# Three Gelu expert layers on one core: token-stationary down projections replaced by weight-stationary ones in two column halves

## The chip, the cores and the metric

The kernel runs on one core of one Trainium2 chip. The metric is device time in microseconds (us) of a whole execution. Engine names are those of the profile: PE is TensorE (PEld its weight loads), DVE is VectorE, ACT is ScalarE, POOL is GpSimd, SP is the engine that only issues transfers.

## The reference

A four-stage network on x of shape (4, 32, 32, 64): 4096 tokens of 64 channels. Each stage has a convolution-like part and a mixture-of-experts part. Stages 0, 1 and 2 use Gelu experts and differ in the number of experts E, the inner width and in how the gates are made (token router, one router row per image, graph attention):

```python
# stage 0: E = 8, inner width 256; stage 1: E = 8, 128; stage 2: E = 4, 128
out = zeros_like(xf)                                   # xf: 4096 x 64
for e in range(E):
    h = gelu(xf @ W1[e] + b1[e], approximate=False)
    out = out + gates[:, e:e+1] * (h @ W2[e] + b2[e])  # two gates per token are nonzero
```

Stage 3 uses Silu-gated experts with inner width 684 and is not touched by the change except for renumbered semaphores.

## The kernel before

One program, five engine streams, ordered by semaphores alone. 128 partitions hold tokens; a tile is 128 tokens x 64 channels, 32 tiles in all, handled in NG = 8 groups of GT = 4 tiles (512 tokens). `MOES` lists (experts, rows per chunk, chunks per expert): L0F = (8, 128, 2), L1F = (8, 128, 1), L2F = (4, 128, 1). A chunk is 128 inner values of one expert. The document calls the three layers L0, L1 and L2 and the Silu layer L3.

`experts(m)` exists once per engine, and each is a hardware loop of four turns with two groups in a turn:

- PE, `project_up` (matmul at line 1393): for each chunk two float16 matmuls (high and low part of the weights), 128 x 128 weights stationary, 512 tokens moving, into PSUM bank `ps[0]` or `ps[1]`.
- ACT (line 1133): Gelu with bias from PSUM to `hS` in float32, one 128x512 instruction per chunk.
- PE, `project_down` (line 1403), one expert behind: the *hidden values* are stationary. For each of 4 tiles and each chunk a float32 matmul loads 128 x 128 hidden values as weights and moves the 64 columns of the down weights `dn`; the result is tokens x channels in `ps[4]` or `ps[5]`. The profile shows a float32 matmul as two records, each with its own weight load.
- DVE, `combine` (lines 628 and 632): multiplies the expert's output by its gate into `comb`, and adds `comb` to the residual `X` (`Y` in L1).
- Once per group: DVE copies the group's gates (line 618), PE turns them (1411), ACT copies them to SBUF (1138), PE multiplies them with the biases b2 (1416), DVE adds that (622).

Beside L0 and L1 the DVE sorts edge keys for the graph of stage 2: `sort_segment` (five rounds per group, one each before the `combine` of experts 0 to 4) and `sort_list` (three rounds per group). Beside L2, POOL scales and splits the stage 3 weights in eight pieces (`cut`, lines 1624 to 1626): SP loads a piece (lines 452 and 455) into one of two slots in `hS`, POOL cuts it.

At the start SP issues 46 weight loads one after the other (line 403), 12 of them copies of b2 into `db`; DVE and POOL wait for all of them before stage 0's weights are prepared.

Of the kernel before, what the change touches and what calls it, by code (L numbers as in the profile page):

```python
# [33 lines left out]
P = 128  # L34
# [18 lines left out]
CHUNK0 = [NG * sum(e * f for e, _, f in MOES[:m]) for m in range(5)]  # L53
UNIT0 = [NG * sum(e for e, _, _ in MOES[:m]) for m in range(5)]
# [92 lines left out]
def build_program(nc, a, out):  # L147
# [8 lines left out]
    with ctx:  # L156
# [29 lines left out]
        gst = sb("gst", [P, GT * 8])  # L186
        gTs = sb("gTs", [GT * 8, P])
# [12 lines left out]
        db = [sb(f"db{m}", [GT * 8, GT, C]) for m in range(3)]  # L200
# [18 lines left out]
        gT3 = sb("gT3", [16, GN], F16)  # L219
        expsel = sb("expsel", [16, 8, P], F16)  # L220
# [29 lines left out]
        hid = keys[:, 0:4 * GN].rearrange("p (s n) -> p s n", s=4)  # L250
        hidp = hS[:].rearrange("p a n -> p (a n)").bitcast(F16).rearrange("p (a k n) -> p a k n", a=12, k=2)
# [22 lines left out]
        piece = hS[:, 3:12, :].rearrange("p a n -> p (a n)")[:, 0:2 * PIECE].rearrange("p (s n) -> p s n", s=2)  # L274
# [72 lines left out]
        bias_done = sem("bias_done")  # L347
        bias_read = sem("bias_read")
# [28 lines left out]
        RING1 = [sum_turned, gate_turned, gate_copied, bias_done, bias_read]  # L377

        W_LOADS = 46
        POOL_CONSTS = 23  # L380
# [9 lines left out]
        def _(sp):  # L390
# [33 lines left out]
            for m in range(3):  # L424
                e = MOES[m][0]
                for j in range(GT):
                    load(db[m][j * 8:j * 8 + e, j, :], a[f"db{m}"])
# [19 lines left out]
            for n in range(PIECES):  # L447
                if n >= 2:
                    sp.wait_ge(piece_cut, n - 1)
                if n < UP_PIECES:  # L450
                    for half in range(2):
                        sp.dma_start(piece[half * C:(half + 1) * C, n % 2], a["up3"][:, n * PIECE:(n + 1) * PIECE]).then_inc(piece_in[n % 2], 16)
                else:
                    k = n - UP_PIECES
                    sp.dma_start(piece[:, n % 2, 0:DN_PIECE], a["dn3"][:, k * DN_PIECE:(k + 1) * DN_PIECE]).then_inc(piece_in[n % 2], 32)
# [10 lines left out]
        def _(v):  # L466
# [145 lines left out]
            def experts(m, T, beside=None, beside_steps=0):  # L612

                E, KH, FC = MOES[m]

                def group(g):
                    v.wait_ge(gate_turned, g + (NG * m + 1))
                    st(v.tensor_copy(gst[:].rearrange("p (t e) -> p t e", t=GT), gate[:, bass.ds(g * GT, GT), :]))
                    tg = T[:, bass.ds(g * GT, GT), :]
                    v.sem_inc(gate_staged, 1)  # L620
                    v.wait_ge(bias_done, g + (NG * m + 2))
                    st(v.tensor_tensor(tg, tg, ps[7][:, 0:GT * C].rearrange("p (t c) -> p t c", t=GT), ALU.add))
                    v.sem_inc(bias_read, 1)

                    def combine(e):
                        u = g * E + (e + UNIT0[m])
                        v.wait_ge(down_done, u + 3)
                        v.tensor_tensor(comb[:, e % 2], ps[4 + e % 2][:, 0:GT * C].rearrange("p (t c) -> p t c", t=GT),  # L628
                                        bc(gst[:].rearrange("p (t e) -> p t e", t=GT)[:, :, e:e + 1], [P, GT, C]),
                                        ALU.mult).then_inc(comb_done, 1)  # L630
                        v.wait_ge(comb_done, u + 3)
                        st(v.tensor_tensor(tg, tg, comb[:, e % 2], ALU.add))

                    for e in range(E):
                        if beside:
                            beside(g, e)
                        combine(e)

                with v.Fori(0, NG // 2) as it:
                    st.enter(it, 2 * (E + 2 + beside_steps))  # L640
                    for half in range(2):
                        group(it * 2 + half)
                    st.leave(NG // 2)

            def experts3():
# [16 lines left out]
                def gate_output(g, e):  # L662
                    u = g * E + e
                    v.wait_ge(down_done, u + (UNIT0[3] + 3))
# [7 lines left out]
                def sum_output(g, e):  # L672
                    v.tensor_tensor(out_sum, out_sum, gated_out, ALU.add).then_inc(comb_done, 1)  # L673
                    v.wait_ge(comb_done, g * E + (e + UNIT0[3] + 3))

# [6 lines left out]
                def rest_of_group(g, last):  # L682

                    v.wait_ge(gate_turned, g + (NG * 3 + 1))
# [92 lines left out]
            experts(0, X, sort_segment, 2 * NEAR_ROUNDS + 2)  # L777
# [71 lines left out]
            experts(1, Y, sort_list, 2 * SHORT_ROUNDS + 1)  # L849
# [206 lines left out]
            answer("act")  # L1056
            for par in range(2):
# [37 lines left out]
        def _(s):  # L1095
# [26 lines left out]
            def experts(m):  # L1122
                E, KH, FC = MOES[m]

                def group(g):
                    for e in range(E):
                        for f in range(FC):
                            k = e * FC + f
                            n = g * (E * FC) + (k + CHUNK0[m])
                            s.wait_ge(hid_full, n + 3)  # L1130
                            if f == 0:
                                s.wait_ge(down_done, g * E + (e + UNIT0[m] + 1))
                            s.activation(hS[0:KH, (e % 2) * FC + f, :], ps[k % 2][0:KH, :], ACT.Gelu,  # L1133
                                         bias=ub[m][0:KH, k:k + 1], scale=UNSCALE).then_inc(hid_act, 1)
                        if e == 0:
                            s.wait_ge(gate_turned, g + (NG * m + 2))
                            s.wait_ge(bias_done, g + (NG * m + 1))
                            s.activation(gTs[:], ps[6][0:GT * 8, 0:P], ACT.Copy).then_inc(gate_copied, 1)

                with s.Fori(0, NG // 2) as it:  # L1140
                    for half in range(2):
                        group(it * 2 + half)

            def experts3():
                E, KH, FC = L3F

                def high(g, k):
                    e = k // FC
                    s.wait_ge(hid_made, g * (E * FC) + (k + 3))
                    if k % FC == 0:  # L1150
                        s.wait_ge(down_done, g * E + (e + UNIT0[3] + 1))
                    s.activation(hidp[:, k % (2 * FC), 0], hid[:, k % 4], ACT.Copy).then_inc(high_done, 1)  # L1152

                def copy_gates(g):
                    s.wait_ge(gate_turned, g + (NG * 3 + 2))
                    s.wait_ge(gates_spread, g * E + 2)
                    s.activation(gT3[:], ps[6][0:16, 0:GN // 2].bitcast(F16), ACT.Copy).then_inc(gate_copied, 1)

                def keep(g, e):
                    s.wait_ge(gates_spread, g * E + (e + 3))  # L1160
                    s.wait_ge(comb_done, g * E + (e + UNIT0[3] + 1))
                    s.activation(outg[:, e % 2], ps[7][:, :], ACT.Copy).then_inc(out_kept, 1)

                def gated(g, k):
                    n = g * (E * FC) + k
                    s.wait_ge(hid_full, n + (CHUNK0[3] + 3))
# [106 lines left out]
        def _(t):  # L1273
# [30 lines left out]
            def experts3():  # L1304
# [15 lines left out]
                def project_down(g, k):  # L1320
                    e, f = k // FC, k % FC
                    t.wait_ge(low_done[k % 2], g * (E * FC // 2) + (k // 2 + 3))
                    if f == 0:
                        t.wait_ge(comb_done, g * E + (e + UNIT0[3] + 1))
# [6 lines left out]
                def turn_gates(g):  # L1331
                    t.wait_ge(gate_staged, g + (NG * 3 + 1))
                    t.wait_ge(gate_copied, g + (NG * 3 + 1))
# [5 lines left out]
                def spread_gates(g, e):  # L1339
                    if e == 0:  # L1340
                        t.wait_ge(gate_copied, g + (NG * 3 + 2))
                    t.wait_ge(out_kept, g * E + (e + 2))
                    t.matmul(ps[7][:, :], expsel[:, e], gT3[:], start=True, stop=True).then_inc(gates_spread, 1)
# [449 lines left out]
```

## Time and profile before

| | us |
|---|---|
| median of 3 runs | 1996.68 |
| lowest and highest run | 1970.69, 2016.62 |
| the profiled execution | 1996.37 |
| its span, first to last instruction | 1994.9 |
| PE busy in the span | 1503.7 (75%) |
| DVE busy | 1427.2 (72%) |
| ACT busy | 804.1 (40%) |
| POOL busy | 758.9 (38%) |

Busy time is summed over the whole span; stages have different limits, so the shares say little about one stage. PE's busy time counts a matmul from start to modelled end, and successive matmuls overlap: the cost of one in a stream is the distance from its start to the next start. The clock granted to TensorE has two levels, shown as 0.5 (1.2 GHz) and 1.0 (2.4 GHz); a mean in between is a mixture in time.

### The profile page before, as it was taken

The page shows a single profiled execution, that of the slowest core. Times are in us where ns is not written, and L with a number is a line of the kernel's source. Part 1 is how long each engine was busy: PE and PEld are TensorE (multiplying, and loading weights), DVE is VectorE, ACT ScalarE, POOL GpSimd, SP SyncE. Part 2 cuts the span into 40 slices and gives each one's busy share as a digit, 9 for nine tenths or more (in the row PEclk, how much of TensorE's full clock was granted, in tenths as well). Part 3 has the DMA queues.
Part 4 walks back from the last instruction along what each step waited for, and adds up shares of the span by engine and source line. Part 5 has one row for each costly group of instructions (what it writes and reads, how often), then busy time and mean ns, then how long its engine had stood idle before and what let it go on. Part 6 is the DMA issues. An engine that isn't in the chain of part 4 may idle for free.

```text
span 1994.9 us, 26482 instructions
## 1 busy us (share of the span) xinstructions
PE 1503.7 (75%) x7250; PEld 886.0 (44%) x7250; DVE 1427.2 (72%) x2424; ACT 804.1 (40%) x1425; POOL 758.9 (38%) x606
## 2 busy tenths in 40 slices
PE   2127999348990499999999827725999999999997
PEld 1125777236760366656666515512333333333333
DVE  6995455766469676667666685478878878878787
ACT  3013444223332211121112012314877777777776
POOL 6940000100000377777777287000333333333333
PEclk8556899657575599989998955656999999999999
DMA  5000000000000000000011041000000000000000
GB/s 129 0 0 1 0 0 0 0 0 1 0 0 0 13 7 6 6 6 6 6 6 6 3 94 50 16 0 1 1 0 0 0 0 0 0 0 0 0 0 22
DMA packets 17114, 19.12 MB, mean 10 GB/s; under 512 B 11504, under 2 KB 14448, under 8 KB 16432
## 3 DMA queue, kind: packets, MB, share of 16 engines
q1 hardware_dynamic: 6832, 15.98, 3.1%
q0 software_dynamic: 10240, 2.64, 2.1%
q8 instruction: 19, 0.31, 0.1%
q14 instruction: 23, 0.19, 0.0%
HBM read 17.02 MB, written 1.57 MB: 9 GB/s over the span
## 4 chain that ended last, share of the span: by engine, by line
issue 34%; POOL 31%; PE 17%; DVE 13%; SPq 1%; ACT 1%; DMA 1%; PEld 0%; POOLq 0%; DVEq 0%; PEldq 0%; ACTq 0%
POOL hS L1705 11%; PE ps L1403 10%; POOL hS L1683 8%; POOL hS L1685 8%; PE ps L1393 4%; POOL hS L1624 2%; DVE hS L743 2%; DVE hS L741 1%; POOL arena L1626 1%; SPq L403 1%; PE ps L1500 1%; DVE lnvar L498 1%; DVE XC L495 1%; DVE lnsum L492 1%; PE ps L1416 1%
## 5 line engine op out<-in xcount | busy, mean ns | idle before, releaser
L1705 POOL TENSOR_TENSOR hS<-keys,hS 128x512 f16<-128x512 f32 x192 | 223.1, 1162 | 524.9 <-ACT hS L1152 524.9
L1316 PE MATMUL ps<-yT,arena 128*128 (+1 forms) x1536 | 397.9, 382 | 27.7 <-DVE keys L655 24.7
L655 DVE SCALAR_TENSOR_TENSOR keys<-ps,sil 128x512 f32<-128x512 f32 x384 | 264.7, 689 | 110.5 <-ACT sil L1168 86.7
L1403 PEld LDWEIGHTS ps<-dn,hS 128*128 128x128 f32 x1792 | 277.2, 233 | 45.0 <-issue 27.0
L1403 PE MATMUL ps<-dn,hS 128*128 128x64 f32 x1792 | 273.3, 314 | 4.0 <-DVE comb L628 3.2
L1168 ACT ACTIVATE sil<-ps 128x512 f32<-128x512 f32 x384 | 229.1, 597 | 116.4 <-PE ps L1316 83.2
L1533 PE MATMUL ps<-Y 128*128 128x128 bf16 x1024 | 258.2, 411 | 4.4 <-DVE Y L942 4.4
L1152 ACT ACTIVATE hS<-keys 128x512 f16<-128x512 f32 x384 | 239.0, 622 | 29.5 <-DVE keys L655 29.5
L1133 ACT ACTIVATE hS<-ps,ub 128x512 f32<-128x512 f32 x224 | 147.4, 685 | 237.0 <-PE ps L1393 235.8
L1316 PEld LDWEIGHTS ps<-yT,arena 128*128 128x128 f16 x1536 | 133.7, 98 | 238.1 <-issue 129.3
L1326 PE MATMUL ps<-hS,dn 128*128 128x512 f16 x768 | 228.7, 380 | 12.7 <-DVE farhi L673 11.6
L1541 PE MATMUL ps<-arena 128*128 128x320 f32 x640 | 212.3, 462 | 29.7 <-DVE arena L981 29.7
L1247 ACT ACTIVATE XC<-iotaP,hS 128x128 f32<-128x128 f32 x160 | 49.0, 389 | 376.2 <-DVE hS L961 376.2
L1683 POOL DMA_INDIRECT hS<-src_rows,hS x160 | 176.5, 1103 | 59.1 <-issue 48.5
L1533 PEld LDWEIGHTS ps<-Y 128*128 128x128 bf16 x1024 | 147.9, 146 | 104.3 <-issue 19.7
L1685 POOL DMA_INDIRECT hS<-dst_rows,hS x160 | 164.9, 1031 | 48.8 <-issue 48.8
L1541 PEld LDWEIGHTS ps<-arena 128*128 128x128 f32 x640 | 129.4, 206 | 83.6 <-DVE arena L981 38.6
L1393 PE MATMUL ps<-yT,up 128*128 x448 | 156.1, 460 | 2.3 <-ACT hS L1133 1.4
L628 DVE TENSOR_TENSOR comb<-ps,gst 128x256 f32<-128x256 f32 x160 | 67.9, 425 | 115.2 <-PE ps L1403 108.8
L981 DVE SCALAR_TENSOR_TENSOR arena<-iotaW,hS 128x640 f32<-128x640 f32 x160 | 139.0, 879 | 0.7
L942 DVE TENSOR_TENSOR Y<-iotaQ,farhi 128x1024 bf16<-128x1024 bf16 x128 | 88.1, 688 | 62.8 <-PE ps L1533 62.8
L660 DVE TENSOR_TENSOR hS<-keys,hS 128x512 f16<-128x512 f32 x192 | 130.8, 681 | 0.1
(318 smaller groups left out, 1580.2 us busy)
## 6 DMA issues: line engine op xcount, KB each, us to landing
hS<-in_up SPq DMA_DIRECT2D x12, 457.5 KB
hS<-src_rows,hS POOLq DMA_INDIRECT x160, 2.6
hS<-dst_rows,hS POOLq DMA_INDIRECT x160, 2.4
hS<-in_dn SPq DMA_DIRECT2D x2, 768.0 KB
X<-in_x SPq DMA_DIRECT2D x1, 1024.0 KB, 5.0
Y<-in_dst SPq DMA_DIRECT2D x1, 1024.0 KB, 6.8
ACC<-in_src SPq DMA_DIRECT2D x1, 1024.0 KB, 8.6
arena<-in_up SPq DMA_DIRECT2D x2, 512.0 KB
```

The source lines that it names most:

```text
L655: v.scalar_tensor_tensor(hid[:, k % 4], ps[2 + k % 2][:, :], UNSCALE * H_SCALE, sil[:, k % 2, :], ALU.mult, ALU.mult).then_inc(hid_made, 1)
L1152: s.activation(hidp[:, k % (2 * FC), 0], hid[:, k % 4], ACT.Copy).then_inc(high_done, 1)
L1168: s.activation(sil[:, k % 2], ps[k % 2][:, :], ACT.Silu, scale=UNSCALE).then_inc(sil_done, 1)
L1316: ins = t.matmul(ps[2 * q + k % 2][:, :], up3[:, part, at:at + P], yT[:, bass.ds(g * GN, GN)], start=(part == 0), stop=(part == 1))
L1326: ins = t.matmul(ps[4 + e % 2][:, :], dn3[:, k], hidp[:, k % (2 * FC), part], start=(f == 0 and part == 0), stop=(f == FC - 1 and part == 1))
L1393: ins = t.matmul(ps[2 * q + k % 2][0:KH, :], w[:, part, k * KH:(k + 1) * KH], x, start=(part == 0), stop=(part == 1))
L1403: ins = t.matmul(ps[4 + e % 2][:, j * C:(j + 1) * C], hS[0:KH, (e % 2) * FC + f, j * P:(j + 1) * P], dn[m][:, e * FC + f, :], start=(f == ...
L1533: ins = t.matmul(ps[5][:, 0:FAR_SIDE * FQ], high, low, start=False, stop=False, skip_group_check=True)
L1541: ins = t.matmul(ps[6 + k][:, 0:16 * MSG], onehot[:, half, c], spread[:, half, c, k * 16:(k + 1) * 16, :].rearrange("p w m -> p (w m)"), s ...
L1683: q.indirect_dma_start(gsrc[:, half, c], None, src_rows, bass.IndirectOffsetOnAxis(ap=ei[:, half, 0, c:c + 1].bitcast(U32), axis=0)).then_ ...
L1685: q.indirect_dma_start(gdst[:, half, c], None, dst_rows, bass.IndirectOffsetOnAxis(ap=ei[:, half, 1, c:c + 1].bitcast(U32), axis=0)).then_ ...
L1705: q.tensor_tensor(slot[:, 1], hid[:, k % 4], slot[:, 0], ALU.subtract).then_inc(low_done[1], 1)
```

## The change

Only the Gelu layers. Their engine streams are rewritten, and written out without the loop:

- A unit is now a *pair* of chunks (one expert in L0, two experts in L1 and L2): 64, 32 and 16 pairs.
- The gates are scaled, split into a high and a low float16 part (`gatep`), staged per group (`gst3`), turned on PE (four transposes), copied by ACT (`gT3`), and spread by PE over the 128 partitions of `ps[6]` or `ps[7]` with `expsel`: one 128x512 float16 matmul per expert.
- DVE multiplies the hidden values by the spread gates (`gate_pair`, in place, 128x1024 per pair in L0, two of 128x512 in L1 and L2). `combine` is gone.
- The down weights are stationary (128 x 64, float32) and 512 gated hidden values move. The two chunks of a pair go to the lower and the upper 64 partitions of `ps[4]`, where all pairs of a group accumulate.
- Once per group ACT copies `ps[4]` (`keep_group`), PE adds both halves while turning them back to tokens x channels and adds the biases by matmuls of 16 rows (`sum_group`), and DVE adds the result to the residual (`add_group`).
- b2 is loaded 6 times in place of 12 and split by three more small POOL instructions; a memset of `gT3` is added. The piece slots move from `hS` to `ACC` and `keys`, and DVE waits for all pieces before it writes `ACC` in stage 3.

```diff
-            def experts(m, T, beside=None, beside_steps=0):
+            def experts(m, T, beside=None):
...
+                st(v.tensor_scalar(gate[:], gate[:], G_SCALE, None, ALU.mult))
+                st(v.tensor_copy(gatep[:, :, 0], gate[:]))
+                st(v.tensor_tensor(gatep[:, :, 1], gate[:], gatep[:, :, 0], ALU.subtract))
+
+                def stage_gates(g):
+                    v.wait_ge(gates_turned, m * NG + g)
+                    v.tensor_copy(gst3[:], gatep[:, g * GT:(g + 1) * GT].rearrange("p t k e -> p t (k e)")).then_inc(gates_staged, 1)
+
+                def gate_pair(g, q):
...
+                    v.wait_ge(chunk_act, 2 * n + 2)
+                    at = 2 * (n % SLOTS)
+                    if FC == 2:
+                        v.wait_ge(spread_done, u + 1)
+                        v.tensor_tensor(hidden[:, at:at + 2], hidden[:, at:at + 2],
+                                        bc(ps[6 + u % 2][:, :].unsqueeze(1), [P, 2, GN]), ALU.mult).then_inc(hid_gated, 1)
+                    else:
+                        for k in range(2):
+                            v.wait_ge(spread_done, u + k + 1)
+                            v.tensor_tensor(hidden[:, at + k], hidden[:, at + k], ps[6 + k][:, :], ALU.mult).then_inc(hid_gated, 1)
...
+                stage_gates(0)
+                for g in range(NG):
+                    for q in range(NQ):
                         if beside:
-                            beside(g, e)
-                        combine(e)
...
+                            for e in range(q * E // NQ, (q + 1) * E // NQ):
+                                beside(g, e)
+                        gate_pair(g, q)
+                        if q == 0 and g + 1 < NG:
+                            stage_gates(g + 1)
+                        if q == NQ - 1 and g:
+                            add_group(g - 1)
+                add_group(NG - 1)
...
             def experts(m):
                 E, KH, FC = MOES[m]
...
+                def keep_group(g):
+                    s.wait_ge(pair_down, PAIR0[m] + (g + 1) * NQ)
+                    s.activation(outsb[:, g % 2], ps[4][:, :], ACT.Copy, scale=W_SCALE).then_inc(group_kept, 1)
...
+                            if g and q == 1 and k == 0:
+                                keep_group(g - 1)
+                        if q == min(2, NQ - 1) and g + 1 < NG:
+                            keep_gates(g + 1)
+                keep_group(NG - 1)
...
+                def spread_gates(g, q):
+                    if q == 0:
+                        t.wait_ge(gates_kept, m * NG + g + 1)
+                    for e in ((q,) if FC == 2 else (2 * q, 2 * q + 1)):
+                        u = GATED0[m] + g * E + e
+                        if u >= 2:
+                            t.wait_ge(hid_gated, u - 1)
+                        t.matmul(ps[6 + u % 2][:, :], expsel[:, e], gT3[:, g % 2], start=True, stop=True).then_inc(spread_done, 1)
+
+                def project_down(g, q):
+                    n = PAIR0[m] + g * NQ + q
+                    t.wait_ge(hid_gated, GATED0[m] + g * E + (q + 1 if FC == 2 else 2 * q + 2))
+                    if q == 0 and m * NG + g:
+                        t.wait_ge(group_kept, m * NG + g)
+                    for k in range(2):
+                        ins = t.matmul(ps[4][k * C:(k + 1) * C, :], dn[m][:, 2 * q + k, :],
+                                       hidden[0:KH, (2 * n + k) % (2 * SLOTS)],
+                                       start=(q == 0), stop=(q == NQ - 1))
+                    ins.then_inc(pair_down, 1)
...
+                def sum_group(g):
+                    t.wait_ge(group_kept, m * NG + g + 1)
+                    t.wait_ge(sum_added, m * NG + g)
+                    for j in range(GT):
+                        o = ps[5][:, 256 + j * C:256 + (j + 1) * C]
+                        for part in range(2):
+                            t.matmul(o, gT3[0:16, g % 2, j * P:(j + 1) * P], dbp[:, m, part], start=(part == 0), stop=False)
+                        ins = t.matmul(o, outsb[:, g % 2, j * P:(j + 1) * P], twoid[:], start=False, stop=True)
+                    ins.then_inc(group_summed, 1)
+
+                turn_gates(0)
+                project_up(0, 0)
+                project_up(0, 1)
+                spread_gates(0, 0)
+                for i in range(NG * NQ):
+                    g, q = divmod(i, NQ)
+                    if i + 2 < NG * NQ:
+                        project_up(*divmod(i + 2, NQ))
+                    if q == min(1, NQ - 2) and g + 1 < NG:
+                        turn_gates(g + 1)
+                    if q == 1 and g:
+                        sum_group(g - 1)
+                    if i + 1 < NG * NQ:
+                        spread_gates(*divmod(i + 1, NQ))
+                    project_down(g, q)
+                sum_group(NG - 1)
```

## Rows read from the trace of the kernel before

**Rows 1.** The page's part 2: granted TensorE clock, 40 slices, tenths.

```profile
PEclk8556899657575599989998955656999999999999
```

**Rows 2.** Stretches of L0, L1, L2 and most of L3: length, busy time, clock.

```profile
165.50:361.30 195.80, 187.49 (x1300) 151.22 (x1300) 99.65 (x281) 85.33 (x137) 0.00 (x0) 0.94 0.00 0
453.40:600.70 147.30, 134.62 (x662) 104.44 (x662) 85.80 (x224) 48.90 (x74) 0.00 (x0) 0.70 0.00 0
1180.20:1286.80 106.60, 84.83 (x342) 62.36 (x342) 53.18 (x80) 27.03 (x42) 54.39 (x18) 0.56 0.14 35
1395.00:1995.00 600.00, 551.79 (x2405) 213.62 (x2402) 478.45 (x697) 456.70 (x821) 218.49 (x188) 0.99 0.01 2
```

**Rows 3.** PE in order of time, L0: start, length, line, tile, records.

```profile
267.63 1.03 PE L1393 MATMUL ps<-yT,up 128*128 x4
...
271.56 0.69 PE L1416 MATMUL ps<-db,gTs 32*128 32x256 f32 x2
272.18 2.00 PE L1403 MATMUL ps<-dn,hS 128*128 128x64 f32 x16
```

**Rows 4.** The chain that ended last, L0: start and length of pieces.

```profile
288.01 3.53 PE ps L1403 x32
...
334.25 3.53 PE ps L1403 x32
```

**Rows 5.** Graph stage, float32 matmuls of 320 columns: by line (min/median/max ns), in time.

```profile
L1541 PE MATMUL ps<-arena x640: 430/432/900, 699.9 to 1138.4; 128*128 128x320 f32 x160
...
905.36 1.26 PE L1541 MATMUL ps<-arena 128*128 128x320 f32 x4
```

**Rows 6.** PE in order of time, L3, at the higher clock.

```profile
1442.05 0.59 PE L1326 MATMUL ps<-hS,dn 128*128 128x512 f16 x2
1442.58 0.38 PE L1343 MATMUL ps<-gT,expsel 16*128 16x512 f16 x1
1442.89 1.04 PE L1316 MATMUL ps<-yT,arena 128*128 x4
...
1466.85 1.10 PE L1348 MATMUL ps<-twoid,farhi 128*128 128x64 f32 x8 [1.14 <-DVE farhi L673]
...
1469.59 0.38 PE L1336 MATMUL ps<-identh,gst 128*16 128x128 f16 x4 [0.34 <-DVEq L686]
```

**Rows 7.** Groups by line and shape: count, busy us, mean ns, idle before.

```profile
L1133 ACT ACTIVATE hS<-ps,ub 128x512 f32<-128x512 f32 x224 | 147.4, 685 | 237.0 <-PE ps L1393 235.8
L628 DVE TENSOR_TENSOR comb<-ps,gst 128x256 f32<-128x256 f32 x160 | 67.9, 425 | 115.2 <-PE ps L1403 108.8
L668 DVE TENSOR_TENSOR farhi<-ps,farlo 128x512 f32<-128x512 f32 x64 | 43.5, 680 | 1.2 <-ACT farlo L1162 1.2
L1133 ACT ACT_TABLE_LOAD x12 | 15.4, 1283 | 23.7 <-PE ps L1393 23.7
L591 DVE MAX8 best<-sil 128x8 f32<-128x320 f32 x24 | 11.9, 495 | 4.3 <-DVE Y L622 1.9
L593 DVE MATCH_REPLACE8 sil<-best,sil 128x320 f32<-128x320 f32 x24 | 11.4, 476 | 0.0
```

**Rows 8.** Stretches inside L1 and L2 (columns as in rows 2).

```profile
488.00:525.00 37.00, 36.16 (x138) 28.22 (x139) 18.47 (x49) 10.31 (x17) 0.00 (x0) 0.50 0.00 0
...
1237.00:1287.00 50.00, 44.67 (x199) 33.63 (x197) 18.87 (x47) 15.75 (x24) 0.00 (x0) 0.64 0.00 0
```

**Rows 9.** L2 in order of time: DVE beside POOL's cuts.

```profile
1177.05 2.90 DVE L564 TENSOR_TENSOR gate<-gate,gsum 128x128 f32<-128x128 f32 x1
...
1218.69 4.09 POOL L1624 TENSOR_SCALAR hS<-hS 128x1536 f32<-128x1536 f32 x1 [0.20 <-POOL arena L1626]
1219.70 2.48 DVE L632 TENSOR_TENSOR X<-X,comb 128x256 f32 x1
```

**Rows 10.** The start in order of time: SP's loads of b2, and DVE's wait.

```profile
17.94 4.31 SPq L403 DMA_DIRECT2D db<-in_db  x12
...
32.17 0.75 DVE L718 TENSOR_REDUCE small<-hS 64x1 f32<-64x576 f32 x1 [2.66 <-DMA hb<-in_wavelet]
```

More of the change, by code:

```diff
@@ L52 @@
 MOES = [L0F, L1F, L2F, L3F]
-CHUNK0 = [NG * sum(e * f for e, _, f in MOES[:m]) for m in range(5)]
-UNIT0 = [NG * sum(e for e, _, _ in MOES[:m]) for m in range(5)]
+PAIRS = [e * f // 2 for e, _, f in MOES[:3]]
+PAIR0 = [NG * sum(PAIRS[:m]) for m in range(4)]
+GATED0 = [NG * sum(e for e, _, _ in MOES[:m]) for m in range(4)]
+SLOTS = 4
 HEADS, HK = 4, 4
@@ L199, in build_program @@
         dn3 = sb("dn3", [P, DN3 // C, 2 * C], F16)
-        db = [sb(f"db{m}", [GT * 8, GT, C]) for m in range(3)]
+        dbf = sb("dbf", [16, 3, C])
+        dbp = sb("dbp", [16, 3, 2, C], F16)
         rhsq = sb("rhsq", [P, 6, C], BF16)
@@ L425, in _ @@
                 e = MOES[m][0]
-                for j in range(GT):
-                    load(db[m][j * 8:j * 8 + e, j, :], a[f"db{m}"])
+                for k in range(2):
+                    load(dbf[k * 8:k * 8 + e, m, :], a[f"db{m}"])
             load(rq[:, 0:576], a["rhs"])
@@ L1056, in _ @@
             answer("act")
+            v.wait_ge(piece_cut, PIECES)
             for par in range(2):
@@ L1123, in experts @@
                 E, KH, FC = MOES[m]
[L1125 to L1138, printed above, removed]
@@ L1140, in experts, with keep_gates @@
-                with s.Fori(0, NG // 2) as it:
-                    for half in range(2):
-                        group(it * 2 + half)
+                NQ = PAIRS[m]
+                def keep_gates(g):
+                    s.wait_ge(gates_turned, m * NG + g + 1)
+                    if m * NG + g > 1:
+                        s.wait_ge(sum_added, m * NG + g - 1 - (g > 1))
+                        s.wait_ge(group_summed, m * NG + g - 1)
+                    s.activation(gT3[0:16, g % 2], ps[5][0:16, 0:GN // 2].bitcast(F16), ACT.Copy).then_inc(gates_kept, 1)
@@ new lines, in project_up @@
+                def project_up(g, q):
+                    for k in range(2):
+                        c = 2 * (PAIR0[m] + g * NQ + q) + k
+                        at = (2 * q + k) * KH
+                        if c >= 4:
+                            t.wait_ge(chunk_act, c - 3)
+                        for part in range(2):
+                            ins = t.matmul(ps[c % 4][0:KH, :], up[m][:, part, at:at + KH], yT[:, g * GN:(g + 1) * GN],
+                                           start=(part == 0), stop=(part == 1))
+                        ins.then_inc(chunk_up, 1)
@@ L1574, in _ @@
         def _(q):
-            for m in range(3):
-                q.memset(db[m][:], 0.0)
-            q.engine_nop().then_inc(pool_const, 1)
+            q.memset(dbf[:], 0.0).then_inc(pool_const, 1)
             cst = [1]
```

179 lines of the change are left out of this document (78 added, 101 removed).

## The prediction

> **What bounds the kernel now.** I read the clock line of the page first, then stretches, then PE's own order, then prices. The clock line [rows 1] shows PE at the full clock in some stages and at a mixture in others, so a microsecond of PE work has two prices. The stretches [rows 2] give the three layers from "gates ready" to "last addition": L0 195.8 us at a mean clock of 0.94, L1 147.3 us at 0.70, L2 106.6 us at 0.56; together 449.7 us, the only time that the change can move much. In all three PE is the busiest engine (187, 135 and 85 us); DVE and ACT lie far below.
>
> PE's order in L0 at the full clock [rows 3] shows what it is busy with: four up matmuls take 1.03 us, the sixteen records of one expert's down projection 2.00 us, that is (2.00 - 0.28)/15 = 0.115 us from record to record. Such a record moves only 64 columns; the 128-column weight load ahead of each sets its pace. Check: a group of eight experts should cost 8 x (0.88 + 16 x 0.115) + 0.7 for the bias [rows 3] + about 0.3 for the gates = 22.8 us; the chain of waits shows two groups in 334.25 - 288.01 = 46.2 us, 23.1 each [rows 4]. So PE bounds L0, and weight loads are two thirds of that. In L1 the same work stays at the lower clock for 37 us on end with PE busy for 36.2 [rows 8], and L2 is at 0.64 even after POOL has finished.
>
> **The change part by part, at the full clock.** *Up* stays: records of 512 float16 columns follow each other by (1.04 - 0.38)/3 = 0.22 us [rows 6], four make 0.88 per pair. *Spread* is new: 0.22 per expert, so 0.22 per pair in L0 and 0.44 in L1 and L2.
>
> *Down* is the unknown. Float32 records of 320 columns follow each other by (1.26 - 0.43)/3 = 0.277 us [rows 5]; for 512 columns 0.443. A pair has two matmuls, four records. If the halves run one after the other, a pair costs 4 x 0.443 = 1.77 us; if they overlap wholly, 0.89; if they overlap only where a record of one half follows a record of the other, three record times, 1.33. No pair of matmuls on two column halves is in this trace, so these are the bounds. I take 1.33: the records stand in the order lower, lower, upper, upper, and in every stretch read PE's matmuls start in program order, so the second lower record holds back the upper ones.
>
> *Changing the array's shape*: going from the full array to a 16-row tile delays the next matmul by about 0.09 us, going back as much [rows 6] (two records from 1442.05 free PE at 1442.49, the next starts at 1442.58; it frees PE at 1442.80, the next starts at 1442.89). Two such changes per pair: 0.2. The bounds are 0 and 0.4. So the rows make it 0.2 x 112 = 22 us. The Trainium skill, TensorEngine Tiling (Array Packing), Key Properties, says that a change of tiling mode drains TensorE, which speaks against alternating shapes in every pair as here; TensorE: Matmul & The Clock Gate, Part 2, puts a drain at about 128 cycles, 0.053 us at 2.4 GHz, so by these pages an estimate of 224 x 0.053 = 12 us would stand in place of the 22. The rows agree that it is not free, and their larger price is kept.
>
> *Per group*, four gate turns 0.38 and four float32 turns about 0.95 [rows 6], eight bias matmuls of 16 rows and their changes of shape, between 0.2 (64 columns at the rate of rows 6) and 1.8 us (0.22 each); I take 0.75. Together 2.1, against 1.0 before.
>
> A pair then costs 0.88 + 0.22 + 0.2 + 1.33 = 2.63 us in L0 and 2.85 in L1 and L2. L0: 64 x 2.63 + 8 x 2.1 = 185; L1: 32 x 2.85 + 17 = 108; L2: 16 x 2.85 + 17 = 62. Sum 355 us.
>
> *What hides behind PE.* ACT: two Gelus, 1.37 per pair [rows 7], and two copies per group. DVE: from 0.425 for 256 and 0.680 for 512 elements with one PSUM operand [rows 7], a gate multiplication of 1024 costs 1.20 in L0 and 2 x 0.68 in L1 and L2. Both lie under 2.6. Of the twelve table loads nine go with the loop; they are part of the time that the sum replaces.
>
> *What is not hidden.* (a) Per layer: three small DVE instructions on the gates, then the chain turn, copy, spread, Gelu, multiplication before the first down projection, and copy, sum, addition at the end. I put 5 us on it, from instructions of 0.3 to 1.2 us, and 4 us for a start at the lower clock: 27 us in all. (b) L1: a sort round costs 0.50 + 0.48 and some steps [rows 7], 1.25 us, and two of them now stand before the first multiplication of a group. DVE needs 0.4 + 2.5 + 1.4 there; spreading the next pair waits for that multiplication (both PSUM banks are in use), and the down projection is queued behind it. About 0.8 us per group, 6 us. (c) L2: with two pairs per group, the next group's gates are copied by ACT only after `sum_group`, with PE queued behind: 0.8 x 8 = 6 us. (d) L2 beside POOL: DVE instructions with two SBUF operands stretch while POOL cuts, 0.425 to 2.48 us, and the last gate product to 2.90 [rows 9], while those with one PSUM operand stay at their length. The multiplications are of the second kind; the three gate instructions (6.5 us) and the staging copies of about five groups (2.2 us each, 11 us) are not, and PE waits for the staging. (a) to (d) make 57 us.
>
> At the start SP issues six loads less, 6 x 0.36 = 2.2 us; DVE waits for the last load 2.66 us [rows 10], so about 2 us are gained. The larger memsets and the three POOL instructions lie beside DVE's convolution. The wait for `piece_cut` costs nothing: POOL is done by 1237 [rows 8] and DVE comes to it after L2; it would cost 20 us if L2 ended that much before POOL.
>
> Sum: 449.7 - (355 + 57) = 37 us less, and 2 at the start: 1996.4 - 39 = 1957 us. The profiled execution took 1996.37 us (span 1994.9), within 0.4 us of the median of the runs shown, so no correction is due.
>
> **The rivals.** *Whole overlap.* Both halves stream at once, a pair's down projection costs 0.89, 0.44 us less in 112 pairs: 49 us. DVE then shows through: the first five pairs of each L0 group with their sort round need 1.25 + 1.20 against PE's 2.2, and L1's first pair waits longer; 15 us come back. 1957 - 49 + 15 = 1923 us. For it: nothing in the two halves shares output partitions. Against it: the order of the records. The same page of the Trainium skill (Key Properties) says that tiles operate independently and different tiles can execute in parallel, which would give this case; TensorE: Matmul & The Clock Gate, Part 3, says that matmuls start and end in strict program order, which gives the forecast's. No row here shows either for column tiles.
>
> *No overlap: the change does not do what it says.* The halves run one after the other, 1.77 us per pair, 49 us more; the L1 stall (6 us) goes under it. 1957 + 49 - 6 = 2000 us, no change. For it: every matmul of the trace of before that shares rows with its neighbour runs behind it.
>
> *Slower.* On top of no overlap each of the four records waits for its own weight load, because the loads are not taken ahead across the changes of shape. A float32 load sets a pace of 0.115 us at 128 columns [rows 3]; 4 x 0.115 x 112 = 52 us: 2052 us. It decides from a down cost of 1.33 + 79/112 = 2.03 us per pair on (the forecast's 39 us and another 40). For it: after a change of shape the load starts only just ahead of its matmul [rows 6]. Against it: within one shape, loads run ahead.
>
> *The clock* works inside each of these: if L1 and L2 stayed at 0.70 and 0.56 [rows 2], their 170 us of PE work would take (108/0.70 + 62/0.56) = 265 us, 95 us more. I hold it to be unlikely, as the stretch of L3 whose matmuls move 512 columns stands at 0.99 [rows 2] although its groups have gaps above 1 us [rows 6].
>
> **How the numbers follow.** Forecast (partial overlap) 0.42, with its own range 1935 to 1980 from the bounds of the shape changes and of the per-group work; whole overlap 0.22; no overlap 0.25; slower, by exposed loads or by the clock, 0.11. Two per cent, about what a measurement of this kernel can tell from no change, puts the lines at 1957 and 2037. Half of the forecast, nearly all of the whole overlap and a little of the rest lie below: faster 0.46. Slower 0.11. Same 0.43. The range from 1905 to 2030 takes in whole overlap with its 15 us not given back and no overlap with 30 us of lower clock; the tails outside hold about 0.2.
>
> **What would show it.** Down records in pairs on a 128*64 tile: starts 0.44 us apart throughout mean no overlap; two of four close together mean overlap, and the gap between the second lower and the first upper record tells which kind. L0's clock should stay near 1.0 and L1's and L2's rise to 0.85 or more. L0 should take about 195 us (185 and 10), L1 about 124, L2 about 95. The per-group work should show as 2 us on PE. In L2 the staging copy should stretch beside POOL. The prediction is wrong if the down pair lies outside 0.9 to 1.8 us, if the clock stays low, or if DVE in L0 and L1 turns out to end the waits of PE in most pairs.

## The result, and the profile after

The changed kernel takes 1903.5 us (median of 10 executions, 1894.4 to 1906.9) against 1996.4 us (median of 10, 1970.7 to 2016.6): a ratio of 0.958 with a 95% interval of 0.954 to 0.962. The forecast of 1957 us was 53.5 us too high, and the result lies 1.5 us below the low end of the range. The profiled execution took 1903.1 us, with a span of 1900.7. Single executions of the kernel before scatter by some 2% with the granted clock, so the ratios here compare the faster executions of both kernels and can differ a little from the quotient of the medians.

The page's clock line of the changed kernel, which answers to [rows 1]:

```profile
PEclk8557999559955889999989768657999999999999
```

The stretches of the changed kernel that answer to [rows 2]: layers 0, 1 and 2 from "gates ready" to "last addition", then everything behind layer 2. After the stretch stand its length, the busy time of PE, PEld, DVE, ACT and POOL (instructions in brackets), PE's granted clock, the DMA share and GB/s.

```profile
161.90:328.15 166.25, 162.48 (x736) 53.54 (x736) 118.83 (x220) 89.60 (x145) 0.00 (x0) 0.98 0.00 1
420.15:528.30 108.15, 101.76 (x480) 37.05 (x480) 70.85 (x163) 49.45 (x81) 0.00 (x0) 0.97 0.00 1
1105.60:1203.45 97.85, 73.51 (x320) 27.31 (x320) 45.48 (x52) 29.30 (x49) 54.06 (x18) 0.78 0.15 40
...
1203.44:1900.70 697.26, 577.35 (x2664) 240.12 (x2664) 567.24 (x871) 482.78 (x870) 223.26 (x192) 0.93 0.01 3
```

The same last stretch of the kernel before:

```profile
1286.80:1994.90 708.10, 588.73 (x2664) 234.62 (x2664) 567.27 (x871) 488.00 (x870) 223.11 (x192) 0.93 0.01 3
```

| stretch | before | forecast | after | difference to before |
|---|---|---|---|---|
| up to layer 0's gates | 165.5 | 163.5 | 161.9 | -3.6 |
| L0 | 195.8 | 195 | 166.3 | -29.5 |
| L1 | 147.3 | 124 | 108.2 | -39.1 |
| L2 | 106.6 | 95 | 97.9 | -8.7 |
| behind L2 (layer 3) | 708.1 | 708 | 697.3 | -10.8 |
| what lies between the layers | 671.6 | 671.6 | 669.3 | -2.3 |
| span | 1994.9 | | 1900.7 | -94.2 |

Two things stand out. Layer 0 lost 29.5 us where 1 was forecast. And layer 3, which the forecast left alone, lost 10.8 us with the same number of PE instructions (2664). How the pairs of L0 run now is seen in PE's order in time (start, length, line, tile, records), the counterpart of [rows 3]; L1427 is up, L1438 spread, L1446 down, L1457 the gate turns, L1466 and L1467 the sum of a group:

```profile
247.42 1.08 PE L1446 MATMUL ps<-hS,dn 128*64 128x512 f32 x4
248.43 1.04 PE L1427 MATMUL ps<-yT,up 128*128 128x512 f16 x4
249.39 0.39 PE L1457 MATMUL ps<-identh,gst 128*16 128x128 f16 x4
249.72 0.23 PE L1466 MATMUL ps<-dbp,gT 16*128 16x64 f16 x2
249.87 0.43 PE L1467 MATMUL ps<-twoid,hS 128*128 128x64 f32 x2
...
251.72 0.38 PE L1438 MATMUL ps<-gT,expsel 128*128 128x512 f16 x1
252.03 1.08 PE L1446 MATMUL ps<-hS,dn 128*64 128x512 f32 x4
253.04 1.04 PE L1427 MATMUL ps<-yT,up 128*128 128x512 f16 x4
253.91 0.38 PE L1438 MATMUL ps<-gT,expsel 128*128 128x512 f16 x1
254.22 1.08 PE L1446 MATMUL ps<-hS,dn 128*64 128x512 f32 x4
255.23 1.04 PE L1427 MATMUL ps<-yT,up 128*128 128x512 f16 x4
256.11 0.38 PE L1438 MATMUL ps<-gT,expsel 128*128 128x512 f16 x1
```

From one down projection to the next is 254.22 - 252.03 = 2.19 us; the forecast had 2.63. Four float32 records, 0.443 us each, are through in 1.01 us (254.22 to 255.23), changes of shape included. In the stretch from 254.31 to 254.50 two records are under way at once, both inside 0.65 us:

```profile
254.22 0.65 PE L1446 MATMUL ps<-hS,dn 128*64 128x512 f32 x2
```

### The profile page after: what moved, and what is told of

It is laid out like the page before. It is cut to its first block, busy times and chain, and to the rows that moved or that the text cites. A ratio compares the mean times of both kernels' runs of the same rounds, so it can differ in the third digit from the quotient of the medians.

```text
span 1900.7 us, 22924 instructions
## 1 busy us (share of the span) xinstructions
PE 1416.8 (75%) x6474; PEld 689.5 (36%) x6474; DVE 1419.8 (75%) x2273; ACT 799.5 (42%) x1440; POOL 760.4 (40%) x608
## 4 chain that ended last, share of the span: by engine, by line
issue 35%; POOL 34%; DVE 14%; PE 14%; ACT 2%; PEld 1%; DMA 0%; POOLq 0%; DVEq 0%; PEldq 0%; SPq 0%; ACTq 0%
POOL hS L1759 11%; POOL hS L1737 9%; POOL hS L1739 9%; PE ps L1446 4%; PE ps L1427 4%; DVE hS L769 2%; PE ps L1467 1%; POOL arena L1679 1%; PE ps L1438 1%; DVE hS L767 1%; POOL ACC L1677 1%; POOL keys L1677 1%; DVE hS L780 1%; PE ps L1554 1%; DVE lnvar L510 1%
## 5 line engine op out<-in xcount | busy, mean ns | idle before, releaser
L1353 PE MATMUL ps<-yT,arena 128*128 (+1 forms) x1536 | 397.5, 382 | 28.7 <-DVE keys L681 25.7
L1363 PE MATMUL ps<-hS,dn 128*128 128x512 f16 x768 | 229.1, 380 | 12.9 <-DVE farhi L699 11.5
L1353 PEld LDWEIGHTS ps<-yT,arena 128*128 128x128 f16 x1536 | 138.6, 98 | 238.6 <-issue 117.6
L1173 ACT ACTIVATE hS<-ps,ub 128x512 f32<-128x512 f32 x224 | 140.2, 680 | 52.8 <-PE ps L1427 52.6
L1446 PE MATMUL ps<-hS,dn 128*64 128x512 f32 x448 | 125.8, 641 | 1.2 <-DVE hS L643 0.9
L1427 PE MATMUL ps<-yT,up 128*128 128x512 f16 x448 | 124.5, 405 | 0.0
L1363 PEld LDWEIGHTS ps<-hS,dn 128*128 128x128 f16 x768 | 71.2, 98 | 116.3 <-DVE farhi L699 29.7
L1319 PE MATMUL ps<-identh,yg 128*128 128x128 f16 x192 | 27.1, 292 | 109.4 <-DVE yg L544 91.2
```

The source lines that it names most:

```text
L1353: ins = t.matmul(ps[2 * q + k % 2][:, :], up3[:, part, at:at + P], yT[:, bass.ds(g * GN, GN)], start=(part == 0), stop=(part == 1))
L1363: ins = t.matmul(ps[4 + e % 2][:, :], dn3[:, k], hidp[:, k % (2 * FC), part], start=(f == 0 and part == 0), stop=(f == FC - 1 and part == 1))
L1427: ins = t.matmul(ps[c % 4][0:KH, :], up[m][:, part, at:at + KH], yT[:, g * GN:(g + 1) * GN], start=(part == 0), stop=(part == 1))
L1446: ins = t.matmul(ps[4][k * C:(k + 1) * C, :], dn[m][:, 2 * q + k, :], hidden[0:KH, (2 * n + k) % (2 * SLOTS)], start=(q == 0), stop=(q == ...
```

## The experiments

### Does the gain come from the two halves running side by side?

Both down matmuls of a pair write the lower 64 partitions, so that nothing can run beside anything:

```diff
-ins = t.matmul(ps[4][k * C:(k + 1) * C, :], dn[m][:, 2 * q + k, :], ...,
-               start=(q == 0), stop=(q == NQ - 1))
+ins = t.matmul(ps[4][0:C, :], dn[m][:, 2 * q + k, :], ...,
+               start=(q == 0 and k == 0), stop=(q == NQ - 1 and k == 1))
```

> Both matmuls of a pair write partitions 0 to 63 of the accumulator, one behind the other, so that nothing can run beside anything; eviction and the four float32 turns read those 64 partitions alone. Work, shapes, gates, loop and clock stay those of the changed kernel. Theory (in the changed kernel the two column halves run wholly side by side, and that is the main part of the gain): a pair's down projection goes from 1.0 to about 1.9 us, 0.89 more; 64 pairs of L0 give 57 us, 32 of L1 28 less some 6 that the sort's wait hides, 16 of L2 14 less some 4: about 90 us, 1990 us in all. Rival (the gain comes from the written-out loop, the table loads and the clock): no more than 20 us slower, under 1925 us. The partial overlap of the forecast: 0.44 us per pair, about 45 us, 1948 us.

Measured: 1991.5 us (1980.3 to 1999.8), ratio to the kernel before 1.000 (0.996 to 1.004). PE's order in time in L0 (the second row of 256.60 is only the stretch from 256.62 to 256.90):

```profile
256.28 0.39 PE L1438 MATMUL ps<-gT,expsel 128*128 128x512 f16 x1
256.60 1.93 PE L1446 MATMUL ps<-hS,dn 128*64 128x512 f32 x4
258.46 1.04 PE L1427 MATMUL ps<-yT,up 128*128 128x512 f16 x4
...
256.60 0.64 PE L1446 MATMUL ps<-hS,dn 128*64 128x512 f32 x1
```

The three layers:

```profile
162.95:386.80 223.85, 221.17 (x736) 71.92 (x736) 118.79 (x219) 90.03 (x145) 0.00 (x0) 0.97 0.00 1
478.88:611.60 132.72, 129.94 (x480) 46.16 (x480) 70.78 (x163) 49.36 (x81) 0.00 (x0) 0.95 0.00 1
1190.09:1293.00 102.91, 80.56 (x320) 30.73 (x320) 43.95 (x51) 29.24 (x49) 54.02 (x18) 0.86 0.14 37
```

The four records now last from 256.60 to 258.46, 1.86 us instead of 1.01, and the first one runs alone. L0 grows by 57.6 us (expected 57), L1 by 24.6 (about 22), L2 by 5.1 (about 10). So the overlap is worth 88 us in this kernel. Without it the new form is no gain: its L0, at 223.9 us, is 28 us longer than that of the kernel before [rows 2]; how much of the 88 us the rest of the change gives away again is seen with the written-out loop below.

### In what order does PE begin the matmuls of the two halves?

The forecast rested on program order. Here each down matmul is cut into two of 256 columns, with lower and upper in turn:

```diff
-for k in range(2):
-    ins = t.matmul(ps[4][k * C:(k + 1) * C, :], ..., hidden[...],
+for k, h in ((0, 0), (1, 0), (0, 1), (1, 1)):
+    cols = slice(h * 256, (h + 1) * 256)
+    ins = t.matmul(ps[4][k * C:(k + 1) * C, cols], ..., hidden[..., cols],
```

> Each down matmul is cut into two of 256 columns, issued lower a, upper a, lower b, upper b. Theory (a matmul begins as soon as its neighbour in program order has begun, if the two share no rows and columns of the array; the records of one float32 matmul are two passes of one instruction and hold nobody back): the halves still run side by side, 1.0 us per pair, within 15 us of the changed kernel's 1903 (twice as many weight loads, 8 of 64 columns per pair). Rival (weight loads of the second half come late when matmuls are short): up to 0.1 us for each of the four extra, 0.4 per pair, 45 us slower.

And then with both quarters of the lower half first:

```diff
-for k, h in ((0, 0), (1, 0), (0, 1), (1, 1)):
+for k, h in ((0, 0), (0, 1), (1, 0), (1, 1)):
```

> The same four matmuls of 256 columns, issued lower a, lower b, upper a, upper b. Theory (PE begins matmuls in program order): lower b begins when lower a has ended, upper a beside lower b, upper b after it: three quarters of 0.44 us, 1.33 us per pair instead of 0.89; 0.44 us in 112 pairs is 49 us, less some 6 hidden in L1: about 1945 us, and some 45 us above the kernel with the quarters in turn. Rival (the two halves have queues of their own and each runs ahead in its half): no difference from the quarters in turn.

Measured: 1900.3 us (1893.5 to 1907.5) in turn and 1906.5 us (1902.2 to 1908.1) by half, 6 us apart where program order would have given some 45. The quarters by half, L0, and only the stretch from 254.70 to 254.80 in the second row:

```profile
254.29 0.38 PE L1438 MATMUL ps<-gT,expsel 128*128 128x512 f16 x1
254.60 1.09 PE L1447 MATMUL ps<-hS,dn 128*64 128x256 f32 x8
255.62 1.04 PE L1427 MATMUL ps<-yT,up 128*128 128x512 f16 x4
...
254.60 0.44 PE L1447 MATMUL ps<-hS,dn 128*64 128x256 f32 x2
```

Eight records are through in 1.02 us, and two of them run from 254.60 on, although the next matmul in program order (lower b) uses the same columns as the first. With the halves serial two records of one half did not run together, so the second is the upper half's: it began ahead of lower b. The theory fell, the rival stood. How far ahead this goes, eighths tell: matmuls of 128 columns, first in turn,

```diff
+for k, h in [(k, h) for h in range(4) for k in range(2)]:
+    cols = slice(h * 128, (h + 1) * 128)
```

> Each down matmul cut into four of 128 columns, issued lower a, upper a, lower b, upper b and so on: 16 weight loads of 64 columns per pair. Theory (the loads into the two halves run side by side like the matmuls): 1.0 to 1.1 us per pair, 1903 to 1915 us. Rival (loads follow one another, about 0.075 us each, 1.2 us per pair): 0.2 to 0.3 us more per pair, 1925 to 1935 us.

then four lower ones ahead of four upper ones:

```diff
-for k, h in [(k, h) for h in range(4) for k in range(2)]:
+for k, h in [(k, h) for k in range(2) for h in range(4)]:
```

> The same eight matmuls of 128 columns, all four of the lower half first, then the four of the upper. Theory (a half begins its matmuls however many of the other half stand ahead in program order): the time of the kernel with the eighths in turn. Rival (TensorE looks only a few instructions ahead, enough for the two of the quarters but not for four matmuls of two passes each): up to 0.44 us more per pair, up to 45 us more than the eighths in turn.

Measured: 1904.7 us (two executions, 1900.5 and 1909.0) in turn, 1948.4 us (1947.7 and 1949.0) by half. The in-turn order in L0:

```profile
258.03 1.09 PE L1447 MATMUL ps<-hS,dn 128*64 128x128 f32 x16
259.05 1.04 PE L1427 MATMUL ps<-yT,up 128*128 128x512 f16 x4
```

and the order by half; the second row is only the stretch from 258.40 to 258.42:

```profile
258.33 1.58 PE L1447 MATMUL ps<-hS,dn 128*64 128x128 f32 x16
259.85 1.04 PE L1427 MATMUL ps<-yT,up 128*128 128x512 f16 x4
...
258.33 0.32 PE L1447 MATMUL ps<-hS,dn 128*64 128x128 f32 x1
```

By half, the pair lasts 1.58 - 1.09 = 0.49 us longer, 4.4 records of 0.11 us, and the first record runs alone. The first upper record begins 0.49 us after the first lower one (258.83, four records of 0.11 us later). So here the upper half waits until some four records of the lower are through. In these runs a matmul on the free half began at once with four records of the other half ahead of it (the quarters), and not with eight (the eighths). In turn, 16 weight loads per pair cost nothing that shows.

At last, a matmul on the full array between the halves: the up matmuls of a later pair.

```diff
-if i + 2 < NG * NQ:
-    project_up(*divmod(i + 2, NQ))
...
 for k in range(2):
+    if k:
+        between()      # project_up of the pair after next
     ins = t.matmul(ps[4][k * C:(k + 1) * C, :], ...)
```

> The four up matmuls of a later pair, on the full array, stand between the lower and the upper down matmul. Theory (only neighbours in program order run side by side): the lower half costs 0.89 us alone and the upper 0.89 alone, and two more changes of shape cost 0.1 each: 0.9 to 1.1 us more per pair, 112 pairs: 1903 plus 90 to 115 us, about 2005 us. Rival (overlap does not need neighbours): only the changes of shape, 0.2 us per pair, 22 us: 1925 us.

Measured: 2010.8 us (2009.0 to 2013.6), in the expected band. L0:

```profile
255.16 1.04 PE L1448 MATMUL ps<-hS,dn 128*64 128x512 f32 x2 [0.46 <-ACT hS L1162]
256.13 1.04 PE L1427 MATMUL ps<-yT,up 128*128 128x512 f16 x4
257.10 1.07 PE L1448 MATMUL ps<-hS,dn 128*64 128x512 f32 x2
```

Each half now takes about 0.97 us by itself. The wait of 0.46 us for ACT comes at the start of a group; such waits sum to 5 us in the kernel, so they do not make the growth of 107 us. With a full-array matmul between the halves, the overlap is gone.

### Where do layer 3's 11 us come from?

The change made the selector and the gates that layer 3 spreads 128 rows high (zeros below the 16). This undoes that in layer 3 alone:

```diff
-t.matmul(ps[7][:, :], expsel[:, e], gT3[:, 0], start=True, stop=True)
+t.matmul(ps[7][:, :], expsel[0:16, e], gT3[0:16, 0], start=True, stop=True)
```

> The changed kernel, but layer 3 spreads its gates from 16 rows again (16 of the 128 rows of selector and gates), as before; layers 0 to 2 keep 128 rows. Theory (in layer 3 the gain of some 11 us comes from a change of shape that the change took away in passing: 1.81 us from one down matmul over a spread to the next before, 1.63 after, 0.18 us in 64 spreads): 11.5 us slower, 1915 us, and layer 3 as long as before. Rival (layer 3 gained from something else, such as an earlier start of the clock or of its weights): no difference, 1903 us.

Measured: 1910.4 us (1905.1 to 1920.9), 7 us above the changed kernel, whose slowest execution took 1906.9. The profile decides, as layer 2, which the edit leaves alone, happened to be short in this execution (87.5 us). Its stretch behind layer 2:

```profile
1197.54:1904.60 707.06, 587.24 (x2664) 233.85 (x2664) 567.26 (x870) 488.19 (x870) 223.53 (x192) 0.93 0.01 3
```

PE's order in time around a spread of it (L1363 down, L1380 spread, L1353 up):

```profile
1333.74 0.59 PE L1363 MATMUL ps<-hS,dn 128*128 128x512 f16 x2
1334.27 0.38 PE L1380 MATMUL ps<-gT,expsel 16*128 16x512 f16 x1
1334.58 1.04 PE L1353 MATMUL ps<-yT,arena 128*128 x4
1335.45 0.59 PE L1363 MATMUL ps<-hS,dn 128*128 128x512 f16 x2
```

The changed kernel at the same place:

```profile
1331.90 0.59 PE L1363 MATMUL ps<-hS,dn 128*128 128x512 f16 x2
1332.33 0.38 PE L1380 MATMUL ps<-gT,expsel 128*128 128x512 f16 x1
1332.55 1.03 PE L1353 MATMUL ps<-yT,arena 128*128 x4
1333.41 0.59 PE L1363 MATMUL ps<-hS,dn 128*128 128x512 f16 x2
```

From down to down over a spread: 1.71 us with 16 rows, 1.51 with 128. Layer 3's stretch is back at 707.1 us, as before (708.1). A full-height spread with 112 rows of zeros is 0.2 us cheaper than a 16-row one that changes the array's shape twice.

### What do the written-out loop and the clock give?

The kernel before with its group loop written out, and nothing else:

```diff
-with t.Fori(0, NG // 2) as it:
-    for half in range(2):
-        group(it * 2 + half)
+for g in range(NG):
+    group(g)
```

(the same on ScalarE and VectorE.)

> The kernel before with one edit: the group loop of the three Gelu layers is written out on TensorE, VectorE and ScalarE, as in the changed kernel. Nothing else of the change. Theory (the gain is the overlap and what goes with it; a table load of 1.28 us lies in gaps of ScalarE, which is not the bound): 0 to 8 us less, 1988 to 1996 us. Rival (loop and the nine table loads are on the path): 9 x 1.28 = 11.5 us and some branches, up to 20 us less, 1976 us.

Measured: 1970.0 us (1967.1 to 1979.7), ratio 0.985 (0.976 to 0.994): more than the theory's 8 us, and more than the rival's 20; the rival is nearer. Part of it is the loop: an L0 group takes 22.4 us in this profile, against 23.1 [rows 4]. The rest cannot be separated from the clock. What the clock costs is seen in two groups of this kernel's L1, the same 83 PE instructions each:

```profile
441.89:463.94 22.05, 21.57 (x83) 16.97 (x83) 10.72 (x29) 5.21 (x9) 0.00 (x0) 0.50 0.01 1
...
498.89:513.23 14.34, 11.95 (x83) 9.03 (x83) 10.72 (x28) 5.76 (x10) 0.00 (x0) 1.00 0.01 2
```

At 1.2 GHz (0.50) a group lasts 22.05 us, at 2.4 GHz 14.34. The changed kernel's L1 group lasts 12.96 us at 1.00:

```profile
435.80:448.76 12.96, 12.72 (x63) 4.71 (x64) 8.70 (x20) 6.00 (x10) 0.00 (x0) 1.00 0.00 0
```

So against the written-out loop at the same clock the new form gives L1 only 8 x 1.38 = 11 us of its 39; the rest is the clock, with a little from the loop. Nor is that gain TensorE's work: at 1.00 PE is busy for 11.95 us of the old group and for 12.72 of the new one. The new form takes away waits: 2.4 us of the old group are idle, 0.2 of the new.

Whole kernels, as ratios to the kernel before, put the parts of the change in order: the written-out loop alone 0.985, with the new form but without the overlap 1.000 (the serial halves), with the overlap 0.958. So the new form without its overlap costs what the loop gave, and the net gain is the size of what the overlap is worth.

Whether L1 of the kernel before can run at that clock is asked by doing its up projection twice, and nothing else of the change:

```diff
+for again in range(2 if m == 1 else 1):
     for q, w in enumerate(ups):
         for part in range(2):
```

> The kernel before with each up projection of layer 1 alone done twice (the second overwrites the first with the same values): 128 more matmuls that move 512 columns. Theory (layer 1 before was slow because TensorE stood at the lower clock with matmuls of 64 columns, and wide matmuls bring the higher clock): a group takes 8 x (0.88 + 0.92) + 1 = 15.4 us at the higher clock, the layer about 131 us instead of 147.3, although it does more; some 16 us less in all, 1980 us. Rival (the clock has another cause and stays at 0.70): 128 x 0.22 / 0.70 = 40 us more, 2036 us.

Measured: 1983.1 us (1963.0 to 2002.1), ratio 0.994 (0.990 to 0.999), with 128 matmuls more. Layer 1:

```profile
445.70:580.67 134.97, 125.48 (x788) 88.01 (x788) 85.76 (x224) 48.90 (x74) 0.00 (x0) 0.97 0.00 0
```

L1 takes 135 us at a clock of 0.97 where it took 147.3 at 0.70 [rows 2], although it does more (expected 131). This execution is the fastest of the ten, but the mean clock of the whole execution points the same way: 0.833 to 0.859 in the ten, 0.805 to 0.834 in thirteen executions of the kernel before on the same chip. So L1 before was slow by its clock, and with this work added the clock rose. What exactly makes the clock fall within a stretch of the same work was not tried.

### What holds layers 1 and 2 of the changed kernel?

L2 first. VectorE and GpSimd of the changed kernel, at the start of L2:

```profile
1108.84 3.83 DVE L630 TENSOR_TENSOR gatep<-gate,gatep 128x256 f16<-128x256 f32 x1
1112.70 4.76 DVE L634 COPY gst<-gatep 128x64 f16<-128x64 f16 x1
...
1108.74 3.64 POOL L1679 TENSOR_TENSOR arena<-ACC,arena 128x1830 f16<-128x1830 f32 x1
1112.58 4.84 POOL L1677 TENSOR_SCALAR keys<-keys 128x1830 f32<-128x1830 f32 x1 [0.20 <-POOL arena L1679]
```

The staging copy, 0.17 us in L0 and L1, begins 0.12 us after a GpSimd instruction of 4.84 us and ends with it. The next four copies take 4.26, 3.47, 1.43 and 0.71 us, and each ends within 0.05 us of the GpSimd instruction beside which it began. The Trainium skill, SBUF — State Buffer, Who interferes with whom, says that the port pair these two engines share is an exclusive lock held for the whole instruction; these rows agree. TensorE can transpose the gates from where they were made, so the copy can go:

```diff
-v.tensor_copy(gst3[:], gatep[:, g * GT:(g + 1) * GT].rearrange("p t k e -> p t (k e)"))
...
-ins = t.transpose(ps[5][0:16, j * C:(j + 1) * C].bitcast(F16), gst3[:, j], identh[:])
+ins = t.transpose(ps[5][0:16, j * C:(j + 1) * C].bitcast(F16),
+                  gatep[:, g * GT + j].rearrange("p k e -> p (k e)"), identh[:])
```

> The changed kernel without the staging copy of the gates: TensorE transposes them from where VectorE made them, which holds the same 16 values per token in the same order. Theory (in layer 2 TensorE waits for the copies that stretch to 4.8 us beside GpSimd: 4.76 before the first turn, 3.9 and 2.6 us later): about 11 us less in layer 2 and a little from the clock, 1890 us. Rival (the wait moves on to the gates' copy by ScalarE, or to the clock): under 4 us less, 1900 us. Layers 0 and 1 change by under 1 us each, as there the copy takes 0.17 us.

Measured: 1886.8 us (1886.0 to 1887.8), 17 us under the changed kernel. L2:

```profile
1105.95:1188.40 82.45, 69.02 (x320) 27.12 (x320) 30.86 (x43) 29.32 (x49) 54.04 (x18) 0.83 0.18 46
```

97.9 us became 82.5. PE's busy time fell with it from 73.5 to 69.0 us, as the clock rose from 0.78 to 0.83; that leaves some 11 us for the waits, as expected. (L2 also varies by itself: with the copy in place it took 87.5 us in the profile with 16-row spreads.) Next, the sort is moved behind the multiplication, one round to a pair; in L1 two rounds stood ahead of the first:

```diff
-for e in range(q * E // NQ, (q + 1) * E // NQ):
-    beside(g, e)
 gate_pair(g, q)
+beside(g, q)
```

> The changed kernel with the sort beside layers 0 and 1 moved: one round after a pair's gate multiplication, not (in layer 1) two rounds ahead of it. The same instructions. Theory (in layer 1 a group lasts 12.96 us where 4 pairs of 2.41 and 2.4 for the group make 12.0, since the spread waits for a multiplication that stands behind two rounds): 0.9 us less in 8 groups, layer 1 from 108 to 101 us, 1896 us in all; layer 0 as before. Rival (VectorE has no room in layer 1 wherever the rounds stand): within 2 us of 1903.

Measured: 1899.9 us (1899.4 to 1901.9), 3.6 us less, which is within the scatter of the changed kernel (1894.4 to 1906.9). The stretch decides: L1 goes from 108.2 to 103.2 us, 5 of the 7 expected. Both together:

> Both edits together: no staging copy of the gates, and one sort round after each pair's multiplication. Theory: the gains add, as they lie in different layers: 1887 - 7 = 1880 us. Rival (the sort's move brings nothing): 1887 us.

Measured: 1882.4 us (1880.7 to 1883.4), ratio to the kernel before 0.950 (0.938 to 0.961): 21 us under the changed kernel, about the sum of the two; L1's stretch is 102.9 us. This is the fastest version of the study.

## Why the prediction was wrong

**The step that failed** is the down projection, D = 1.33 us per pair, taken because "the records stand in the order lower, lower, upper, upper", so that "the second lower record holds back the upper ones". The records run in twos, one of each half; D is the forecast's own lower bound of 0.89 and 0.12 for shapes. That is 0.44 us in 112 pairs, 49 us, nearly the whole miss of 53.5. The forecast let the second record of the lower matmul hold back the upper matmul, although both records belong to one instruction; in the runs not even a whole second instruction of the lower half did so (quarters by half); with four instructions ahead the upper half lagged by about two of them (eighths by half). The two pages of the Trainium skill that were set against each other are now weighed by runs: TensorEngine Tiling (Array Packing), Key Properties (tiles operate independently), agrees with the kernel and the quarters; of TensorE: Matmul & The Clock Gate, Part 3 (strict program order), the quarters by half show the opposite for the start, within those few instructions, and the measurement decides. The eighths by half lie between the two.

**What else missed.** Layer 3 was not costed, although the diff heightens its spread and [rows 6] held the price: 0.09 us for going to a 16-row tile and as much for coming back, in 64 spreads 11.5 us; 10.8 came. The start gave 3.6 us instead of 2. Against these stands L2's clock, 0.78 where 0.85 or more was expected: 16 pairs of 2.41 and eight groups of 2.4 are 58 us at 2.4 GHz, PE was busy for 73.5, so 16 us went to the clock where 4 were allowed (in the execution with L2 at 87.5 us, PE was busy for 69.2, so this loss varies). By terms: 49 + 11 + 2, and some 2 between the layers, less 12 for L2's clock, are 52 of the 53.5; what is left are small terms of both signs.

**What held.** Up, spread and shape changes: 0.88 + 0.22 + 0.2 forecast; measured 0.88 from L1427 to L1438, 0.31 from there to L1446 and 0.12 in D, together 1.31. The per-group work was 2.4 us (4.61 from one down projection to the next around it, less 2.19) for a forecast 2.1. L1's clock rose to 0.97. The costs not hidden: L2's gate instructions and first copy took 12.0 us (1105.67 to TensorE's first turn at 1117.64) and later copies made TensorE wait 6.5, together 18.5 for (d)'s 17.5; the next group's gate copy cost 0.76 us six times, 4.6 for (c)'s 6; the sort in L1 was worth 5 us when moved, 3.5 of it as a recorded wait for DVE, for (b)'s 6.

**The rivals.** Whole overlap (1923 us) was the right mechanism. It was still 20 us high: 15 of them were to come back through DVE in L0 and L1, while PE's waits for DVE sum to 0.9 us in L0 and 3.5 in L1, and layer 3's 11 were missing. No overlap (2000 us) was run as the serial halves: 1991.5, close to the rival once layer 3's 11 are taken off. Exposed weight loads did not appear, even with 16 loads per pair.

## What to carry to other kernels

Two matmuls that each fill half of the array's columns ran side by side in full here, in float32 too, when the two halves were issued in turn; a full-array matmul between them took the whole gain away, and four matmuls of one half ahead of the other's took half of it (1948 us). Before a kernel is called bound by TensorE, read at which clock each stretch runs: here layer 1 stood at 0.70 before and at 0.97 after, and most of its 39 us came with that; the new form at the same clock was worth 11. And read a diff for edits in passing: a spread widened from 16 to 128 rows was worth 11 us in a layer that the change was not about.

## What the runs showed of the hardware beyond what was expected

- TensorE begins a matmul on a free column half ahead of an earlier one on the busy half: with four records of the other half ahead it does so at once (1.02 us for eight records of 256 columns), with eight ahead it lags by some four (first start 0.49 us late, and 1.58 us against 1.09 for sixteen records of 128).
- The clock alone makes a group of 83 PE instructions 14.34 or 22.05 us long, and adding 128 matmuls of 512 columns made that layer 12 us shorter in the profiled execution, with its clock at 0.97 in place of 0.70.
- A VectorE copy of 64 float16 columns takes 0.17 us alone and up to 4.76 us beside GpSimd: all five stretched copies of L2 end with the GpSimd instruction beside which they began, within 0.05 us.
